# Two transformer layers with attention: last attention's q and k as rounded parts of 24 rows a head, values normalised in three steps, new instruction orders

### What does this kernel compute?

```python
# layer 0: 16 heads of 64; layer 1: 16 heads of 8; x is (4, 256, 128), context (4, 256, 96)
h = layernorm(x);  x = attention(h, h) + x
h = layernorm(x);  x = attention(h, context) + x
h = layernorm(x);  p = h @ w1 + b1
x = (p[:, :512] * gelu(p[:, 512:])) @ w2 + b2 + x          # layer 0
h = layernorm(x);  x = x + mha(h, h)                       # layer 1, with biases on q, k, v
h = layernorm(x);  x = x + mha(h, context)                 # the last attention
h = layernorm(x);  x = x + gelu(h @ w1.T + b1) @ w2.T + b2
# attention: softmax(q @ k.T * d ** -0.5) @ v @ wo + bo
```

### What does the change do?

Unit 5's weights for q and k are laid out on the host in four groups of 128 rows, with every head's 8 rows three times (24 of its 32 rows). ScalarE rounds the products to fp32r with a factor per row; VectorE adds the rounding remainder in the rows that are to hold it. One fp32r matmul then gives hi*hi + hi*lo + lo*hi, so `P` and `F` of unit 5 are single-pass. The biases come in by a row of ones beside the context (k) and by two matmuls `b` (q). The transposed scores of unit 5 go in pairs of blocks, and for blocks 2, 4 and 6 the shift `E` may come before the scores. `V` and `o` of layer 1 go in three steps instead of two. The two first statistics share one addition and one power. The gated part of layer 0's feed-forward takes its second tile in two pieces, the last `up` goes in four. All four order lists, and the lists of which engine copies and which normalises, are new.

```diff
-SECOND = {4: ((0, 1, 2, 3), (4, 5), (6, 7)), 5: ((0, 1), (2, 3), (4, 5, 6, 7))}
+SECOND = {4: ((0, 1, 2, 3), (4, 5, 6, 7)), 5: ((0, 1), (2, 3), (4, 5), (6, 7))}
+
+AHEAD = ((5, 2), (5, 4), (5, 6))
...
+NORMED = ((0, 2), (2, 3), (3, 4))
...
+VALUES1 = ((4, 0), (4, 1), (5, 0), (7, 0))
...
# pe, from the last feed-forward piece of layer 0 on
-        PV31 o30 o31 ln30 warm00 warm00 warm00 k40 ln21 warm00 q40 gate01 up01 warm00 down01 P40 ln31 warm00 warm00 k41
-        warm00 warm00 v41 v40 P41 F40 F41 E40 E41 E42 E43 F42 E44 E45 E46 E47 PV40 PV41 PV42 PV43 r40 o40 o41 warm40
-        warm40 warm40 warm40 warm40 ln40 warm40 warm40 warm40 q50 P50 warm40 P51 F50 E50 E51 F51 E52 E53 F52 E54 E55 E56
-        E57 PV50 PV51 PV52 PV53 r50 o50 warm50 o51 warm50 warm50 ln50 warm50 warm50 up10 up11 down10
+        gate00 T34 T35 up00 T36 T37 PV30 PV31 down00 o30 o31 warm00 ln30 warm00 v40 warm00 k40 ln21 q40 gate01 up01
+        gate02 up02 down01 k51 P40 ln31 warm00 k41 k50 warm00 v41 P41 F40 E40 E41 E42 F41 E43 E44 E45 PV40 PV41 E46 E47
+        PV42 PV43 r40 warm40 warm40 o40 o41 o42 b50 warm40 ln40 warm40 warm40 warm40 q50 q51 P50 warm40 warm40 warm40
+        warm40 P51 F50 E50 E51 E52 F51 E53 E54 F52 PV50 PV51 E55 E56 F53 E57 PV52 PV53 r50 o50 o51 warm50 warm50 o52
+        warm50 warm50 ln50 warm50 warm50 warm50 up10 up11 up12 up13 down10
...
# dve, unit 5
-        stat40 z40 ln40 down01 q50 S50 S51 S52 S53 S54 S55 S56 S57 V50 V51 stat50 z50 ln50 down10
+        M43 V40 V41 V42 stat40 z40 ln40 q50 q51 S50 S51 S52 S53 S54 S55 S56 S57 V50 V51 V52 stat50 z50 ln50 down10
...
-            "qkv1c": [(wk1_cas, wk1_ca), (wv1[1], wv1_ca), (wq1_cas, wq1_ca)],
+            "qkv1c": [(wk1_cas, wk1_ca), (wv1[1], wv1_ca), (wq1_cas, wq1_ca), (q1_bias, q1_bias_in)],
...
+                        if cross:
+
+                            if kind == "k":
+                                pe.wait_ge(ctx_loaded, 16)
+                                for j in range(2):
+                                    last = mm(b[:, j * S:(j + 1) * S], wk1_cas[:, 2 * i + j, :], c32_ones[:, :], start=True, stop=True)
+                            else:
+                                pe.wait_ge(h32_ready, nth(h32_ready, "ln", 4, 0))
+                                for c in (2 * i, 2 * i + 1):
+                                    last = mm(b[:, c % 2 * P:(c % 2 + 1) * P], wq1_cas[:, c, :], h_of(4, 0), start=False, stop=(c == 2 * i + 1))
+                            last.then_inc(side_ready, 1)
...
+                    elif kind == "b":
+
+                        pe.wait_ge(exp_ready, nth(exp_ready, "X", 4, 6))
+                        pe.wait_ge(w_loaded["qkv1c"], 16 * len(weights["qkv1c"]))
+                        for n in range(2):
+                            mm(banks[BANK1["q", 5, n]][:, 0:2 * P], q1_bias[:, 0:P], q1_bias[:, P + 2 * P * n:P + 2 * P * (n + 1)],
+                               start=True, stop=False, tile_position=(DC, 0))
...
+                                    else:
+                                        last = mm(o[n][:, j * S:(j + 1) * S], q1_parts[r:r + SLOT, 2 * i + j, :], k1_parts[r:r + SLOT, 2 * i + j, :],
+                                                  start=True, stop=True, tile_position=(r, 0))
...
+                            for j, n in itertools.product(range(2), blocks if u == 5 else ()):
+                                r, copy, ahead = SLOT * (n % 4), 2 * (n // 4) + j, (u, n) in AHEAD
+                                last = mm(score_bank_of(BLOCKS * u + n)[:, tt * S + j * P:tt * S + (j + 1) * P], k1_parts[r:r + SLOT, copy, tt * P:(tt + 1) * P],
+                                          q1_parts[r:r + SLOT, copy, :], start=(tt == 0 and j == 0 and not ahead), stop=(tt == 1 and j == 1 and ahead),
+                                          tile_position=(r, 0))
+                        last.then_inc(scored, 1)
...
+                    elif kind in ("q", "k") and u == 5:
+
+                        act.wait_ge(side_ready, nth(side_ready, *task))
+                        part, scores = parts1_of(task)
+                        which = PART_Q if kind == "q" else PART_K
+                        fn(part, scores, ACT.Copy, scale=cols[:, which:which + 1]).then_inc(qk1_part, 1)
...
+                        if u == 0 and i == 0:
+                            continue
+                        for tt in range(TT) if u == 0 else (i,):
+                            dve.wait_ge(stats_done, nth(stats_done, "stat", u, tt))
+                            nc.vector.bn_aggr(mv[:, tt, :], stats[:, tt, :]).then_inc(mean_var, 1)
...
+                    elif kind in ("q", "k") and u == 5:
+
+                        dve.wait_ge(qk1_part, nth(qk1_part, *task))
+                        part, scores = parts1_of(task)
+                        low = LOW_Q if kind == "q" else LOW_K
+                        nc.vector.scalar_tensor_tensor(part, scores, cols[:, low:low + 1], part.bitcast(F32), ALU.mult, ALU.add)\
+                            .then_inc(k1_split if kind == "k" else (q1_first, q1_last)[i], 1)
...
-                        dve.wait_ge(pv_done, nth(pv_done, "PV", u, 2 * i + 1))
-                        turned = pvT[:, i, :, :]
...
+                        first, end = NORMED[i]
+                        dve.wait_ge(pv_done, nth(pv_done, "PV", u, end - 1))
+                        turned, inverted = pvT[:, first:end, :, :], rd1[:, first:end, :]
```

More of the change, by code:

```diff
@@ L4 @@
+import itertools
 from contextlib import ExitStack
@@ L88 @@
+        z31
     """,
@@ L119, in normer, with pieces_of, piece_at @@
     return "dve" if g in DVE_NORMS else "pool"
+def pieces_of(u, i):
+    return (i,) if u else ((0, 1, 2, 3), (0, 1), (2, 3))[i]
+def piece_at(u, tile, c):
+    if u:
+        return ("up", 1, c), 0
+    return (("up", 0, 0), 3 - c) if tile == 0 else (("up", 0, 1 + c // 2), 1 - c % 2)
 def signals_of(task):
     kind, u, i = task
+    if kind == "stat" and u == 0:
+        return [("stats_done", "dve", 1)] + ([("mean_var", "dve", TT), ("var_eps", "dve", 1), ("rstd_ready", "pool", 1)] if i else [])
     if kind == "stat":
@@ L138, in signals_of @@
         return [("rd_ready", "dve", 1), ("normed_" + engine, engine, 1)]
+    if kind in ("q", "k") and u == 5:
+        return [("side_ready", "pe", 1), ("qk1_part", "act", 1), ("k1_split" if kind == "k" else ("q1_first", "q1_last")[i], "dve", 1)]
     if kind == "q" and u >= 4:
@@ L160, in signals_of @@
         "M": [("max_done", "dve", 1)],
-        "F": [],
+        "F": [("scored", "pe", 1)],
         "E": [("shifted", "pe", 1)],
@@ L165, in signals_of @@
         "glu": [],
+        "b": [],
         "id": [("ident2_ready", "pool", 1)],
@@ L193, in releases_of @@
     kind, u, _ = task
+    if kind == "k" and u == 5:
+        return ("k1_split",)
     if kind == "q" and u >= 4:
@@ L243, in block_task, with second_task @@
     return (kind, u, b // 2 if kind in ("PV", "P") else b)
-SECOND = {4: ((0, 1, 2, 3), (4, 5), (6, 7)), 5: ((0, 1), (2, 3), (4, 5, 6, 7))}
+SECOND = {4: ((0, 1, 2, 3), (4, 5, 6, 7)), 5: ((0, 1), (2, 3), (4, 5), (6, 7))}
+AHEAD = ((5, 2), (5, 4), (5, 6))
+def second_task(g):
+    u, b = divmod(g, BLOCKS)
+    return next(("F", u, i) for i, blocks in enumerate(SECOND[u]) if b in blocks)
+NORMED = ((0, 2), (2, 3), (3, 4))
+VALUES1 = ((4, 0), (4, 1), (5, 0), (7, 0))
 def heads1_of(i):
@@ L292, in build @@
         z = sb("z", [P, TT, D])
-        hs = [sb(f"h{n}", [P, S]) for n in range(6)]
+        hs = [sb(f"h{n}", [P, S]) for n in range(3)]
         h_hi, h_lo = sb("h_hi", [P, S], F32R), sb("h_lo", [P, S], F32R)
-        c32 = sb("c32", [DC, S])
+        c32_ones = sb("c32", [DC + 1, S])
+        c32 = c32_ones[0:DC, :]
         c_hi, c_lo = sb("c_hi", [DC, S], F32R), sb("c_lo", [DC, S], F32R)
@@ L300, in build @@
         V0 = [sb(f"v0_{c}", [P, TT, 1024]) for c in range(2)]
+        hs += [V0[0][:, 1, n * S:(n + 1) * S] for n in range(3)]
+        k1 = V0[0][:, 0, 0:S]
         q1 = late[2].rearrange("p (a b) -> p a b", a=4)
-        k1 = [sb(f"k1_{c}", [P, S]) for c in range(2)]
+        k1_parts, q1_parts = q_hi[0][:, 0:4, :], q_hi[0][:, 4:6, :].rearrange("p a (b c) -> p (a b) c", b=2)
         V1 = [sb(f"v1_{c}", [P, TT, HEADS, SLOT]) for c in range(2)]
@@ L347, in build @@
         o_copied, x_ready, x_copied = sem("o_copied"), sem("x_ready"), sem("x_copied")
-        part_max, shifted, exp_ready, ident2_ready = sem("part_max"), sem("shifted"), sem("exp_ready"), sem("ident2_ready")
+        part_max, shifted, scored, exp_ready, ident2_ready = sem("part_max"), sem("shifted"), sem("scored"), sem("exp_ready"), sem("ident2_ready")
         pv_turned, den_inverted, pv_scaled, o_scaled = sem("pv_turned"), sem("den_inverted"), sem("pv_scaled"), sem("o_scaled")
@@ L355, in build @@
             h_hi_ready, h_lo_ready, w_hi_ready, w_lo_dve, w_lo_pool, ca_lo_ready, c_hi_ready, c_lo_ready, qk_hi, qk_lo,
```

(94 more changed lines are left out.)

103 lines of the change are left out of this document (53 added, 50 removed).

### What does the profiler show before the change?

One profiled execution on the slowest core, in us unless ns is written; L12 is line 12 of the kernel. 1 busy time (PEld: TensorE's weight loads), 2 busy tenths in 40 slices (PEclk: granted clock), 3 DMA queues, 4 the chain that ended last, 5 costly groups with the idle time before them and its releaser, 6 DMA issues.

```text
span 137.3 us, 3372 instructions; the slowest of 8 cores (135.7 to 137.3 us)
## 1 busy us (share of the span) xinstructions
PE 121.4 (88%) x1250; PEld 102.1 (74%) x1250; DVE 85.8 (62%) x223; ACT 77.9 (57%) x221; POOL 44.5 (32%) x61
## 2 busy tenths in 40 slices
PE   2398979999999999999999799989689986999593
PEld 1283867788996889979999799869567765677492
DVE  0664588988956886667588981265874354954510
ACT  3135598988487779996887884117105600066331
POOL 3533815775532304678031981120100012000110
PEclk9999999999999999999999999999999999999959
DMA  4999999600000000000000000000000000000000
GB/s 129 231 300 246 352 352 303 231 7 2 5 0 0 5 0 5 0 2 0 5 2 0 5 0 0 0 7 0 0 5 0 0 5 0 0 0 5 0 0 19
DMA packets 3567, 7.63 MB, mean 56 GB/s; under 512 B 416, under 2 KB 1600, under 8 KB 3424
## 3 DMA queue, kind: packets, MB, share of 16 engines
q1 hardware_dynamic: 3040, 6.59, 15.9%
q10 hardware_dynamic: 400, 0.44, 1.4%
q0 software_dynamic: 112, 0.39, 1.2%
HBM read 7.36 MB, written 0.07 MB: 54 GB/s over the span
## 4 chain that ended last, share of the span: by engine, by line
PE 78%; DVE 11%; issue 3%; ACT 3%; DMA 2%; POOL 2%; DVEq 0%; ACTq 0%; POOLq 0%
PE bank L720 11%; PE bank L694 10%; PE bank L633 9%; PE bank L743 8%; PE bank L592 5%; PE bank L672 4%; PE bank L755 4%; PE bank L645 3%; PE bank L682 3%; PE bank L553 3%; PE bank L568 3%; PE bank L768 2%; DVE z L883 2%; PE bank L533 2%; DMA x_res<-in_x 2%
## 5 line engine op out<-in xcount | busy, mean ns | idle before, releaser
L486 POOL TENSOR_TENSOR probs<-probs,rd 128x512 f32<-128x512 f32 x26 | 26.7, 1041 | 26.9 <-DVE rd L939 26.7
L810 ACT ACTIVATE probs<-bank,neg_max 128x256 f32<-128x256 f32 x64 | 29.6, 478 | 4.4 <-DVE neg_max L932 4.3
L932 DVE TENSOR_REDUCE neg_max<-bank 128x2 f32<-128x512 f32 (+1 forms) x40 | 25.6, 682 | 4.1 <-PE bank L633 3.1
L459 POOL TENSOR_TENSOR rstd<-ve,half_neg 128x1 f32<-128x1 f32 x10 | 5.5, 553 | 47.1 <-DVE ve L878 47.1
L694 PE MATMUL bank<-consts,probs 128*128 128x128 f32 x128 | 17.9, 276 | 0.0
L694 PEld LDWEIGHTS bank<-consts,probs 128*128 128x128 f32 x128 | 14.3, 140 | 2.7 <-issue 1.9
L833 ACT ACTIVATE probsT<-bank 128x512 f32<-128x512 f32 x16 | 8.4, 600 | 13.9 <-PE bank L682 13.9
L720 PE MATMUL bank<-probsT,v 128*64 128x128 f32 x256 | 15.1, 274 | 0.2 <-issue 0.2
L720 PEld LDWEIGHTS bank<-probsT,v 128*64 128x64 f32 x256 | 13.9, 137 | 1.0 <-issue 0.7
L810 ACT ACTIVATION_READ_ACCUMULATOR probs<-bank,neg_max 128x1 f32 x64 | 13.4, 210 | 0.0
L743 PE MATMUL bank<-wo_s,o_un 128*128 128x128 f32 x80 | 10.8, 282 | 0.9 <-DVE o_un L964 0.8
(11 more groups left out here) (110 smaller groups left out, 239.9 us busy)
## 6 DMA issues: line engine op xcount, KB each, us to landing
wo_s<-in_wo SPq DMA_DIRECT2D x1, 1024.0 KB, 14.1
wqk_sa_f<-in_wqk_sa SPq DMA_DIRECT2D x3, 256.0 KB, 6.5
wv_sa_s<-in_wv_sa SPq DMA_DIRECT2D x1, 512.0 KB, 8.2
wq_ca_s<-in_wq_ca SPq DMA_DIRECT2D x1, 512.0 KB, 12.4
w_0s<-in_w SPq DMA_DIRECT2D x1, 512.0 KB, 15.0
wo_s<-in_wo SPq DMA_DIRECT2D x1, 512.0 KB, 10.8
w_1s<-in_w SPq DMA_DIRECT2D x2, 256.0 KB, 9.6
v<-in_wk_ca SPq DMA_DIRECT2D x1, 384.0 KB, 10.8
```

What stands on the lines that cost most here:

```text
L486: nc.gpsimd.tensor_tensor(probs[:, g % PROBS_SLOTS, :, :], probs[:, g % PROBS_SLOTS, :, :], rd[:, g % SLOTS, :].unsqueeze(2).to_broadcast( ...
L810: last = fn(probs[:, g % PROBS_SLOTS, j, :], score_bank_of(g)[:, j * S:(j + 1) * S], ACT.Exp, bias=neg_max[:, g % SLOTS, j:j + 1], accum_o ...
L932: nc.vector.tensor_reduce(minus, scores, AX.X, ALU.max, negate=True).then_inc(max_done, 1)
```

### What were the times without the change?

| | us |
|---|---|
| time, median of 3 runs | 140.39 (139.46 to 140.71) |
| profiled execution, its own time | 139.12 |
| its span, slowest core | 137.3 |
| busy TensorE matmul (PE) | 121.4 |
| busy VectorE (DVE) | 85.8 |
| busy ScalarE (ACT) | 77.9 |
| busy GpSimd (POOL) | 44.5 |

### What happened to the run time?

Slower: a run takes 9.5% more time than it did.

The kernel became slower: 153.73 us (median, 152.69 to 154.0) against 140.55 us in the same comparison, a ratio of 1.095 with a 95% interval of 1.086 to 1.104. The profiled execution took 153.71 us, its slowest core spans 151.9 us.

A forecast was written before the change was run, and what follows sets the result against it. It took TensorE to pace most of the first layer and VectorE's maxima to stay in the last attention. Gains 2.2 + 0.7 + 0.5 + 0.4 + 0.3 - 0.5 = 3.6 us gave 136.8 us, range 134.3 to 139.6.

The forecast's parts named there:

- first layer: First layer: new orders and copy split zero within 1.5 us; joint first statistics start the second normalisation sooner, 0.4 us.
- The rival that was named: New orders stall TensorE in the first layer, 3 us; splits delay maxima, 2.5 us; slower by over 1%: 0.06.
- last attention: Last attention: 2.2 us saved after the last maximum, about 0.7 us by smaller final value normalising and output product.
- attention before the last: Attention before the last: some 0.5 us gained by three steps and earlier exponentials; larger k product may cost 0.5 us.
- last feed-forward: Last feed-forward: its finer pieces give 0.3 us.
- The largest term: Last attention, last maximum to end of exponentials: 3.75 us falls to 1.5 us, so 2.2 us saved.
- One term held: Before the last attention's maxima: q's added ScalarE step, about 0.5 us, evens out the score part's fall from 1.15 to 0.6.
- The term for normalising in three steps: End of the last attention: final value normalising on half the columns, smaller transposes, halved output product; about 0.7 us saved.

### Why was the prediction wrong?

**The step that failed.** The prediction said faster, 136.8 us, and the kernel took 153.7 us, because its sum held compute terms only: it put the first layer at zero within 1.5 us, since no TensorE work goes away there, and gave the changed loads no term at all, without a reason. It left out what the row of ones does to the load that carries it. The change stores that row beside the 96 rows of the context, which turned a 96-row load into a 97-row one. That load then landed 25.4 us after its issue instead of 6.3 us, ScalarE stood 16.5 us for it, and with ScalarE the whole core. With the load split again into 96 rows and one row, bytes and instruction orders unchanged, the kernel took 137.0 us. That is the main cause, and undoing it gives back more than the whole loss against the kernel before: 153.73 - 137.02 = 16.7 us.

**Why 97 rows.** The changed kernel with 112 rows had its load landed after 7.2 us, the kernel before with 97 rows and no other edit became slower by a ratio of 1.056 (1.018 to 1.093). So it is neither the bytes nor the count above 96. While it was late, its queue moved 34 packets from 10 to 20 us, one row every 0.29 us, where the three loads of that queue had been done within 10 us before. The Trainium skill, "DMA: Bandwidth & Descriptors", section "Why a DMA increments its semaphore by 16 and not by 1", states that a load runs on the largest number of DMA engines up to 16 that divides its row count. By that rule, 96 and 112 rows use 16 engines and 97, a prime, uses one; the landing times of the three sizes agree. The packets of ScalarE's queue over the whole kernel fit as well, the kernel before first and the changed one second:

```profile
q10 hardware_dynamic: 400, 0.44, 1.4%
```

```profile
q10 hardware_dynamic: 386, 0.45, 1.2%
```

The three loads of that queue have 128 + 128 + 96 = 352 rows before, which leaves 48 packets, 16 for each load. Now they have 353 rows, which leaves 33: 15 fewer, as when one load has one such packet in place of 16. With 112 rows the queue moved 416 packets, 368 and 48 again. The profile here gives no packets by engine, so the one engine itself was not seen.

**Why it cost so much.** Two things added to it. First, the new list of ScalarE puts the rounding of the context ahead of the second q of the first attention, 10.6 us into the kernel, where the old list had it at 18.7 us; engines work their lists in order, so all later work waited for data that nobody needed yet. With that task alone moved back, the 97-row kernel took 142.8 us. Second, loads on other queues landed late too: the weights of the values after 12.3 us instead of 8.2. They are part of why the 97-row kernel with that task moved back did not get to 137 us: no engine stood for the context there, but TensorE stood 1.9 to 3.4 us for these weights. A third, small part: TensorE's granted clock was 0.50 (1.2 GHz) in the windows from 15 to 30 us, after it had been busy 1.76 of the 5 us from 10 to 15, and its products after the stall took 0.21 us where the same ones took 0.12 us once the clock was back at 1.0.

**The rival that was named** was a stall of TensorE in the first layer by the new orders. With the load repaired the first layer was 1.4 us quicker and the first maximum of the last attention came only 0.08 us later after its opening statistics, so the orders and the added splits do no such harm. A late load was not among the ways considered, though both of its sides were in the whole diff: the added row, and the new place of the rounding in ScalarE's list.

**The terms of the sum**, measured between the kernel before and the changed kernel with the load split, on core 1, whose clock was 1.0 in both. These are the statistics that open each stage, and the last addition, from VectorE's timeline; first the kernel before, then the one with the load split:

```profile
96.29 0.30 DVE L874 BATCH_NORM_STATS2 stats<-bank 128x6 f32<-128x128 f32 x1 [0.58 <-PE bank L768]
112.60 0.30 DVE L874 BATCH_NORM_STATS2 stats<-bank 128x6 f32<-128x128 f32 x1 [0.80 <-PE bank L743]
129.45 0.30 DVE L874 BATCH_NORM_STATS2 stats<-bank 128x6 f32<-128x128 f32 x1 [0.80 <-PE bank L743]
134.59 0.29 DVE L977 TENSOR_TENSOR x_res<-bank,x_res 128x128 f32<-128x128 f32 x1 [2.59 <-PE bank L768]
```

```profile
94.88 0.30 DVE L960 BATCH_NORM_STATS2 stats<-bank 128x6 f32<-128x128 f32 x1 [0.58 <-PE bank L851]
111.73 0.30 DVE L960 BATCH_NORM_STATS2 stats<-bank 128x6 f32<-128x128 f32 x1 [0.64 <-PE bank L828]
127.61 0.30 DVE L960 BATCH_NORM_STATS2 stats<-bank 128x6 f32<-128x128 f32 x1 [0.59 <-PE bank L828]
132.52 0.29 DVE L1075 TENSOR_TENSOR x_res<-bank,x_res 128x128 f32<-128x128 f32 x1 [2.37 <-PE bank L851]
```

| stage | predicted gain, us | measured gain, us |
|---|---|---|
| first layer | 0.4 | 1.41 |
| attention before the last | 0.5 - 0.5 = 0 | -0.54 |
| last attention | 2.2 + 0.7 = 2.9 | 0.97 |
| last feed-forward | 0.3 | 0.23 |
| sum | 3.6 | 2.07 |

That the kernel with the load split took 137.0 us, so near the forecast of 136.8, is in good part luck: on this core 2.07 of the forecast 3.6 us are there, and the forecast started from a median of 140.39 us where the profiled execution took 139.12.

The largest term was mis-sized. From the first maximum to the end of the last exponential of the last attention, the kernel before took 126.29 - 117.54 = 8.75 us and the split kernel 125.07 - 116.75 = 8.32: 0.43 us gained where 2.2 were forecast. The first maximum and the last exponentials, before and then with the load split:

```profile
117.54 4.88 DVE L932 TENSOR_REDUCE neg_max<-bank 128x2 fp32r<-128x512 f32 x8 [0.88 <-PE bank L645]
...
124.23 2.06 ACT L833 ACTIVATE probsT<-bank 128x512 f32<-128x512 f32 x4 [0.78 <-PE bank L682]
```

```profile
116.75 4.87 DVE L1029 TENSOR_REDUCE neg_max<-bank 128x2 fp32r<-128x512 f32 x8 [0.17 <-PE bank L721]
...
123.98 1.09 ACT L920 ACTIVATE probsT<-bank 128x512 f32<-128x512 f32 x2 [0.26 <-PE bank L753]
```

The forecast held the maxima on VectorE to be the limit and all other work done behind them. In the chain of waits with the load split, core 1, TensorE has no gap there: the scores of two blocks take 0.59 to 0.61 us, which for each block is what the four full-precision blocks in 1.15 us took before, and the value products of the first blocks, 1.01 us, now stand ahead of the last shift. From the last maximum, which ends at 121.62 us, to the last exponential there are 3.45 us, not 1.5; two exponentials come last, not one.

```profile
121.00 0.59 PE bank L753 x8
121.60 1.01 PE bank L810 x32
122.61 0.66 PE bank L766 x4
123.27 0.61 PE bank L753 x8
...
123.98 0.35 ACT probsT L920
124.34 0.14 issue
124.48 0.60 ACT probsT L920
```

With those value products moved behind the last shift, the last exponential came 1.01 us sooner, which shows that TensorE's queue was the limit. But the normalisation then began later, and the attention was 0.7 us longer.

One term held. The ScalarE step added to q and the shorter score part cancel: from the opening statistics to the first maximum 4.94 us before, 5.02 after. The term for normalising in three steps came out near in number only: from the last exponential to the next statistics 0.62 us were saved (3.16 to 2.54), where 0.7 was forecast, but with the same three steps and the value products moved behind the last shift this stretch took 4.26 us. So the early value products, which cost the largest term about 1 us, earned this one, and what the three steps give by themselves was not measured. Why the first layer gained 1.4 us was not isolated; its orders, its copies and its joint statistics changed together. The joint statistics alone do not account for it on core 1: the second normalisation started there at 5.08 us instead of 6.26, but the rounding of the normalised values behind it at 8.14 instead of 7.68.

### What carries over to other kernels?

Look at every load whose shape a change touches, not only at its bytes: one added row took the row count from 96 to 97 and cost 16.7 us, while with 112 rows the load landed after 7.2 us. Put a stray row into a load of its own. In an in-order list, a wait for a load belongs just ahead of the first task that needs it: the same late load cost 16.7 us at one place in ScalarE's list and 5.8 us at a later one, where no engine stood for it and what stayed came in part by other loads that landed late. And before a limit is lifted from one engine, add up the other engine's queue over the same stretch.

### What did the runs show of the hardware?

Beside a load that trickles, another that does not depend on it landed later. On all eight cores, the 512 KB of value weights on SyncE's queue landed after 10.9 to 13.7 us in the three kernels with a 97-row context load. In the five profiled kernels with 96 or 112 rows they landed after 7.4 to 10.7 us, but for two of 40 cores: core 7 of the 112-row kernel needed 13.1 us and spans 138.5 us beside seven cores of 134.4 to 134.8, and core 1 of the kernel with the load split and the value products moved needed 12.6 us and spans 138.7 us beside 134.8 to 137.5. So these weights can be late without a 97-row load, and each of the two cores was some 4 us longer than the quickest core of its kernel; the 97-row load makes it the rule. What made them late on the two cores stays open. A second 97-row load, issued behind it and needed only in the second layer, cost nothing that could be measured (137.0 against 137.6 us with it split).
